# Score pass two beside pass one of the next sequence, and the latent norm folded into the weights

## The edit

Both softmax attentions get a class of their own. Pass two of sequence k stands beside pass one of sequence k+1: the slots are made in pairs, a slot of each pass, with pass one always in half 0 of `S` and pass two in half 1. The slots are ordered so that the two of a pair use different heads, and thus different 64-row halves. Their products are issued alternately. `QS`, `KS` and `V` have three buffers in place of two, and the maxima are added into `QS` itself. The stack is made and copied by halves, all copies on ScalarE, which also takes the copy of V from VectorE. The pipeline runs four more steps per stage with parts of the work.

In the latent attention the mean, gamma and beta go into weights of 128 rows, made once: rows of x are scaled by the latent's reciprocal deviation, transposed, and multiplied by `ck` and `wv`. V's bias goes into the output's bias. The preparation runs at the start, for the latent one inside the routed layer ahead of it.

```diff
-        self.QS = sb("QS", [P, 2, G, L], F32R)
-        self.KS = sb("KS", [P, 2, G, L], F32R)
-        self.QM = sb("QM", [P, G, L], F32R)
-        self.V = sb("V", [P, 2, T, NH, ROWS])
+        self.QS = sb("QS", [P, 3, G, L], F32R)
+        self.KS = sb("KS", [P, 3, G, L], F32R)
+        self.V = sb("V", [P, 3, T, NH, ROWS])
...
+class SoftAttention:
+    PASS1 = ((0, 0), (0, 1), (1, 0), (1, 1), (1, 2), (0, 2))
+    PASS2 = ((0, 0), (0, 1), (0, 2), (1, 0), (1, 1), (1, 2))
+
+    def steps(self, step):
+        for k in range(-3, B + 2):
+            step(k)
...
+    def pe(self, pe):
+        def stack(s):
+            pe.wait_ge(e["hi"].sem, e["hi"].at(s))
+            pe.wait_ge(e["lo"].sem, e["lo"].at(s))
+            if has(s - 3):
+                pe.wait_ge(e["ctx"].sem, e["ctx"].at(s - 3))
+            for j in range(2):
+                for h in range(2):
+                    if j:
+                        pe.wait_ge(e["st"].sem, e["st"].at(s, h + 1))
+                    for g in (2 * h, 2 * h + 1):
+                        out = c.A[:, h, (g % 2) * L:(g % 2 + 1) * L]
+                        pe.matmul(out, c.spread[:, 2 * j, g, :], c.hi[:, j, :], start=True, stop=False)
+                        mm = pe.matmul(out, c.spread[:, 2 * j + 1, g, :], c.lo[:, j, :], start=False, stop=True)
+                    mm.then_inc(e["st_ps"].sem, 1)
...
+        def products(slot, lhs, rhs, pr, u, diagonal, n):
+            width, tile = (L, diagonal) if u < 2 else (P, 1 - diagonal)
+            g = 2 * u + n if u < 2 else n
+            for b in range(2):
+                r = 2 * pr + b
+                rows = slice(r * ROWS, (r + 1) * ROWS)
+                right = rhs[rows, g, :] if u < 2 else rhs[rows, g, tile * P:(tile + 1) * P]
+                mm = pe.matmul(slot[:, b, n * width:(n + 1) * width], lhs[rows, g, tile * P:(tile + 1) * P], right,
+                               start=False, stop=True, skip_group_check=True)
+            return mm
+
+        def pair(s1, n1, s2, n2):
+            one, two = has(s1), has(s2)
+            (pr1, u1), (pr2, u2) = self.PASS1[n1], self.PASS2[n2]
+            if one:
+                if n1 == 0:
+                    pe.wait_ge(e["st"].sem, e["st"].at(s1))
+                if n1 > 0:
+                    pe.wait_ge(e["rmax"].sem, e["rmax"].at(s1, n1))
+                elif has(s1 - 1):
+                    pe.wait_ge(e["rmax"].sem, e["rmax"].at(s1 - 1))
+                masks(c.S[:, 0], u1, c.mask_q, 1)
+            if two:
+                if n2 < 2:
+                    pe.wait_ge(e["qm"].sem, e["qm"].at(s2, n2 + 1))
+                if n2 > 0:
+                    pe.wait_ge(e["probs"].sem, e["probs"].at(s2, n2))
+                elif has(s2 - 1):
+                    pe.wait_ge(e["probs"].sem, e["probs"].at(s2 - 1))
+                masks(c.S[:, 1], u2, c.mask_k, 0)
+            count1, count2 = (2 if u < 2 else G for u in (u1, u2))
+            for n in range(max(count1, count2)):
+                if one and n < count1:
+                    mm = products(c.S[:, 0], c.QS[:, s1 % 3], c.KS[:, s1 % 3], pr1, u1, 1, n)
+                    if n == count1 - 1:
+                        mm.then_inc(e["p1"].sem, 1)
+                if two and n < count2:
+                    mm = products(c.S[:, 1], c.KS[:, s2 % 3], c.QS[:, s2 % 3], pr2, u2, 0, n)
+                    if n == count2 - 1:
+                        mm.then_inc(e["p2"].sem, 1)
...
+        def step(k):
+            new, later = k + 2, k + 3
+            pair(k + 1, 0, k - 1, 4)
+            if has(k):
+                maxima(k)
+            if has(new):
+                if self.latent:
+                    scaled_transposes(new)
+                else:
+                    projection(new, 0)
+            pair(k + 1, 1, k - 1, 5)
+            if has(new):
+                if self.latent:
+                    projection(new, 0)
+                projection(new, 1)
+            if has(k - 2):
+                output(k - 2)
+            pair(k + 1, 2, k, 0)
+            if has(k - 1):
+                weighted(k - 1, 1)
+            pair(k + 1, 3, k, 1)
+            if has(k - 1):
+                out_transposes(k - 1)
+            if has(new):
+                values(new)
+            if has(later):
+                x_transposes(later)
+            pair(k + 1, 4, k, 2)
+            if has(new):
+                stack(new)
+            if has(later) and self.latent:
+                latent_rows(later)
+            pair(k + 1, 5, k, 3)
+            if has(k - 1):
+                ctx_transposes(k - 1)
+            if has(k):
+                weighted(k, 0)
...
+    def act(self, act):
+        def step(k):
+            new, later = k + 2, k + 3
+            if has(k - 1):
+                weights(k - 1, 4)
+            if has(new) and self.latent:
+                scaled_copy(new)
+            if has(k - 1):
+                weights(k - 1, 5)
+            if has(k):
+                weights(k, 0)
+            if has(k - 1):
+                o_copy(k - 1, 1)
+            if has(k):
+                weights(k, 1)
+            if has(new):
+                round_hi(new)
+                v_copy(new)
+            if has(later):
+                x_copy(later)
+            if has(k):
+                weights(k, 2)
+            if has(new):
+                stack_copies(new)
+            if has(k):
+                weights(k, 3)
+            if has(k - 1):
+                ctx_copy(k - 1)
+            if has(k):
+                o_copy(k, 0)
+            if has(later) and self.latent:
+                scaled_rows(later)
...
+    def dve(self, dve):
+        def step(k):
+            new, later = k + 2, k + 3
+            if has(k + 1):
+                row_max(k + 1, 0)
+            if has(k):
+                add_max(k)
+            if has(k + 1):
+                row_max(k + 1, 1)
+            if has(new):
+                turn(new, 0)
+            if has(k + 1):
+                row_max(k + 1, 2)
+            if has(new):
+                turn(new, 1)
+                add_turned(new)
+            if has(k - 2):
+                residual(k - 2)
+            if has(k + 1):
+                row_max(k + 1, 3)
+            if has(k - 1):
+                context(k - 1)
+            if has(new):
+                round_lo(new)
+            if has(k + 1):
+                row_max(k + 1, 4)
+            if has(later) and self.latent:
+                latent_norm(later)
+            if has(k - 2):
+                norm_stats(c, e, dve, k - 2)
+            if has(k + 1):
+                row_max(k + 1, 5)
+                max_columns(k + 1)
+            if has(k - 2):
+                norm_write(c, e, dve, k - 2)
...
+        self.following.prepare_pe(pe)
+        self.following.prepared(pe)
...
+        self.following.prepare_dve(dve)
...
-        w1["wqk"] = [w1["wq"], w1["uk"]]
+        w1["wqk"] = [w1["wq"], w1["ck"]]
...
-        phases = [("l0", Attention(c, "rope0", "rope", 0, w0)), ("moe0", Routed(c, "moe0", 0, routed)),
-                  ("l1", Attention(c, "latent1", "latent", 1, w1)), ("l1", ChannelMix(c, "mix1", wm)),
+        phases = [("l0", SoftAttention(c, "rope0", "rope", 0, w0)), ("moe0", Routed(c, "moe0", 0, routed)),
+                  ("l1", SoftAttention(c, "latent1", "latent", 1, w1)), ("l1", ChannelMix(c, "mix1", wm)),
```

More of the change, by code:

```diff
@@ L1493, in __init__ @@
         c, hidden = self.c, w["hidden"]
-        stacks = [t[:].rearrange("p n g l -> p (n g l)") for t in (c.QS, c.KS)]
+        stacks = [t[:, 0:2].rearrange("p n g l -> p (n g l)") for t in (c.QS, c.KS)]
         each = 2 * G * L // hidden
         self.w1_hi = [stacks[x // each][:, (x % each) * hidden:(x % each + 1) * hidden] for x in range(NE)]
-        self.w1_lo = [w["w1_lo"][:, x * hidden:(x + 1) * hidden] for x in range(NE)]
+        spare = [t[:, 2].rearrange("p g l -> p (g l)") for t in (c.QS, c.KS)]
+        half = G * L // hidden
+        self.w1_lo = [spare[x // half][:, (x % half) * hidden:(x % half + 1) * hidden] for x in range(NE)]
         self.hi_made, self.lo_made = c.sem(f"w1_hi_{layer}"), c.sem(f"w1_lo_{layer}")
@@ L2285, in build @@
         w0 = dict(wqk_both=sb("wqk0", [P, 2, 2, P]), wv=sb("wv0", [P, P]), wo=sb("wo0", [P, P]),
-                             bqk=sb("bqk0", [P, 2, 2]), bv=sb("bv0", [P, P]), bo=sb("bo0", [P, P]))
+                             bqk=sb("bqk0", [P, 2, 2]), bvc=sb("bvc0", [P, 1]), bvb=c.rot[:, 0, 0:P], bo=sb("bo0", [P, P]))
         w0["wqk"] = [w0["wqk_both"][:, 0], w0["wqk_both"][:, 1]]
@@ L2289, in build @@
             load("l0", dst[:], d[name])
-        load("l0", w0["bv"][:], row("bv0"))
+        load("l0", w0["bvc"][:], d["bv0"].rearrange("(p o) -> p o", o=1))
         load("l0", w0["bo"][:], row("bo0"))
         w1 = dict(wq=sb("wq1", [P, 2, P]), uk=sb("uk1", [LAT, 2, P]), uv=sb("uv1", [LAT, P]),
[L2294 to L2298, removed]
-        w1["wqk"] = [w1["wq"], w1["uk"]]
```

(31 more changed lines are left out.)

325 lines of the change are left out of this document (added).

## What the kernel has to compute

```python
# first attention (rotary); x is (16, 256, 128)
q = (x @ wq_w + wq_b).reshape(b, l, NH, HD)
k = (x @ wk_w + wk_b).reshape(b, l, NH, HD)
v = (x @ wv_w + wv_b).reshape(b, l, NH, HD)
q = apply_rope(q, pos, ROPE_BASE)
k = apply_rope(k, pos, ROPE_BASE)
...
scores = jnp.where(causal, scores, jnp.finfo(scores.dtype).min)
attn = jax.nn.softmax(scores, axis=-1)
ctx = jnp.einsum('bnqk,bnkh->bnqh', attn, v)
...
return ctx @ wo_w + wo_b

# second attention (latent)
q = (x @ W_q).reshape(...)
lat = x @ W_dkv                       # 32 columns
mu = jnp.mean(lat, axis=-1, keepdims=True)
var = jnp.mean(jnp.square(lat - mu), axis=-1, keepdims=True)
lat = (lat - mu) * jax.lax.rsqrt(var + LN_EPS) * ln_gamma + ln_beta
k = (lat @ W_uk).reshape(...)
v = (lat @ W_uv).reshape(...)
# then rotation of q and k, causal softmax and output as above, without biases
```

## Baseline

| what | value |
|---|---|
| median time of 3 runs | 1913.97 us (1908.39 to 1917.0) |
| span of the profiled execution | 1902.6 us |
| PE (TensorE matmul) busy | 1564.3 us, 82% |
| PEld (TensorE weight load) busy | 1160.9 us, 61% |
| DVE (VectorE) busy | 1043.9 us, 55% |
| ACT (ScalarE) busy | 714.9 us, 38% |
| POOL (GpSimd) busy | 303.7 us, 16% |
| chain that ended last, PE's share | 67% |
| chain, DVE's share | 14% |

### Profiler output for the unedited kernel

One profiled execution on the slowest core, in us unless ns is written; L12 is line 12 of the kernel. 1 busy time (PEld: TensorE's weight loads), 2 busy tenths in 40 slices (PEclk: granted clock), 3 DMA queues, 4 the chain that ended last, 5 costly groups with the idle time before them and its releaser, 6 DMA issues.

```text
span 1902.6 us, 34189 instructions
## 1 busy us (share of the span) xinstructions
PE 1564.3 (82%) x12532; PEld 1160.9 (61%) x12532; DVE 1043.9 (55%) x2878; ACT 714.9 (38%) x1275; POOL 303.7 (16%) x585
## 2 busy tenths in 40 slices
PE   5999999980466149899999999748999799999977
PEld 3666666660366126565656565436666599998667
DVE  4677777724244335555555555483444366665766
ACT  0344443321122113332333333435767455554332
POOL 0000010004322620000000000140111111111333
PEclk7999999955799656867686867687999899999989
DMA  9000000000111100000000000000000000000001
GB/s 312 25 1 1 2 2 1 2 1 28 48 45 45 45 9 1 1 1 1 1 1 1 1 1 1 1 1 1 2 2 2 1 1 2 2 2 2 1 12 34
DMA packets 32884, 30.45 MB, mean 16 GB/s; under 512 B 4736, under 2 KB 29520, under 8 KB 32080
## 3 DMA queue, kind: packets, MB, share of 16 engines
q1 hardware_dynamic: 30672, 24.08, 4.0%
q0 software_dynamic: 2048, 4.20, 0.7%
HBM read 18.05 MB, written 10.22 MB: 15 GB/s over the span
## 4 chain that ended last, share of the span: by engine, by line
PE 67%; DVE 14%; issue 5%; POOL 5%; ACT 4%; DMA 3%; SPq 1%; POOLq 0%; DVEq 0%; ACTq 0%
PE S L368 11%; PE O L1627 6%; PE O L438 6%; PE S L354 4%; PE A L342 4%; PE S L357 4%; PE A L323 3%; PE A L343 3%; ACT probs L652 3%; DMA xin<-moe_rows 3%; DVE nm L842 3%; PE O L442 3%; DVE nm L839 2%; PE O L2042 2%; PE O L396 2%
## 5 line engine op out<-in xcount | busy, mean ns | idle before, releaser
L652 ACT ACTIVATE probs<-S 128x1024 f32<-128x1024 f32 x288 | 291.1, 1026 | 249.4 <-PE S L368 243.8
L839 DVE TENSOR_REDUCE nm<-S 128x4 f32<-128x1024 f32 x128 | 150.5, 1215 | 104.2 <-PE S L368 104.0
L171 POOL TENSOR_TENSOR ve<-mv,eps 128x2 f32<-128x2 f32 x112 | 26.0, 232 | 1110.9 <-DVE mv L163 1110.9
L1695 ACT ACTIVATE probs<-S,eb 128x256 f32<-128x256 f32 x256 | 107.7, 473 | 118.6 <-PE S L1611 118.6
L438 PE MATMUL O<-probs,V 128*32 128x256 f32 x1536 | 135.7, 429 | 4.8 <-ACT probs L652 3.4
L1627 PE MATMUL O<-ew,probs 128*128 128x128 f32 x1024 | 138.6, 278 | 0.3 <-ACT probs L1695 0.2
L659 ACT COPY OT<-O 128x512 f32<-128x512 f32 x96 | 56.3, 587 | 209.0 <-PE O L442 209.0
L368 PEld LDWEIGHTS S<-QM,KS 32*128 32x128 f32 x1024 | 88.7, 227 | 72.5 <-issue 72.5
L342 PE MATMUL A<-hi,spread 128*128 128x256 f32 x384 | 120.2, 340 | 15.1 <-DVE lo L818 9.0
L368 PE MATMUL S<-QM,KS 32*128 32x256 f32 (+1 forms) x1024 | 129.3, 358 | 0.0
L1627 PEld LDWEIGHTS O<-ew,probs 128*128 128x128 f32 x1024 | 125.5, 192 | 5.2 <-ACT probs L1695 3.5
(11 more groups left out here) (328 smaller groups left out, 3334.6 us busy)
## 6 DMA issues: line engine op xcount, KB each, us to landing
ew<-in_w SPq DMA_DIRECT2D x2, 2048.0 KB
moe_rows<-zeros SPq DMA_DIRECT2D x1, 2944.0 KB, 13.2
xin<-moe_rows SPq DMA_DIRECT2D x23, 128.0 KB, 2.3
ew<-in_w SPq DMA_DIRECT2D x2, 1024.0 KB
out<-X SPq DMA_DIRECT2D x16, 128.0 KB, 1.8
moe_made<-ctx_sb SPq DMA_DIRECT2D x12, 128.0 KB, 1.9
moe_made<-ctxT SPq DMA_DIRECT2D x11, 128.0 KB, 1.8
probs<-in_spread SPq DMA_DIRECT2D x1, 1024.0 KB, 4.9
```

Source lines behind the costliest of these rows:

```text
L652: act.activation(c.probs[:, n].rearrange("p b g l -> p b (g l)"), c.S[:, n % 2], ACT.Exp if soft else ACT.Tanh, scale=self.scale).then_inc ...
L839: dve.tensor_reduce(c.nm[:, 1, 2 * pr:2 * pr + 2, 2 * u:2 * u + 2], slot.rearrange("p b (g k) -> p b g k", g=2), AX.X, ALU.max, negate=Tru ...
L1695: act.activation(w["h"][:, x % 2, j], c.S[:, x % 2, bank, col:col + L], ACT.Relu, bias=w["b1"][:, x * self.NJ + j:x * self.NJ + j + 1]).th ...
```

## Forecast, written ahead of the run

The prediction took TensorE to bound both attentions, busy 94 and 92 of 100 us. It summed 1914 - 38 (rotary) - 80 (latent) + 16 (filling and draining) = 1812 us, and said 1800 us for a latent clock staying high, range 1735 to 1870.

## On the chip

Faster: a run takes 12.9% less time than it did.

The kernel after takes 1667.72 us (median of 4 runs, 1665.57 to 1670.65) beside 1915.49 us for the kernel before (1908.39 to 1918.5): a ratio of 0.8708, 95% interval 0.8686 to 0.873.

A forecast was written before the change was run, and what follows sets the result against it.

The forecast's parts named there:

- the latent term: Latent stage: same new order, no small 32-row products, fewer stalls; step 28.6 to 23.6 us, counting part of the gain, 80 us less.
- its own case of a full clock: Latent stage at full clock: a step of 20.5 us, 8 us less, so 130 us would go.
- The rotary term: Rotary stage: pairing the score slots cuts the step from 22.2 to about 19.8 us, 38 us for 16 sequences.
- The mechanism of the pair: Score slots: masks add up, products on opposite halves run together, one wait; 0.95 us for two, not 1.48; six save some 3 us.
- what was said to stay hidden: Each pair's wait for one row maximum (1.22 us) and one exponential (1.02 us), behind 1.4 us or more of other TensorE work.
- The wait for ScalarE's copies inside the stack: Stack made by halves: TensorE waits about 0.5 us for ScalarE's copies, taken off the pairs' saving of some 3 us.
- filling and draining: Ends of each stage, where one pass runs alone: longer by roughly 8 us a stage, 16 us added.
- The feared other side: Single-buffered slots: TensorE waits on maxima, rotary clock falls too, step 27 us, latent gains nothing, about 1990 us; chance of slower 0.08.

## Looking back

### Why the prediction was wrong

The direction was right: faster, by doing pass one and pass two of two sequences in pairs. The size was not: 1800 us were forecast from 1914, and the kernel takes 1667.72 us beside 1915.49, a ratio of 0.8708 (0.8686 to 0.873).

The main cause of the measured outcome is the latent attention: its 15 steps from the first to the last sequence fell from 31.7 to 18.95 us each, 191 of the 234 us between the two profiled executions. Two things share this about equally. About 6.4 us of the 12.75 us a step came with TensorE's clock, 0.73 of full on average in that stage before and 0.99 after, and with 128-row in place of 32-row products: when the old order got these products and three unread projections a step, its clock rose to 1.00, the step fell to 25.3 us and the kernel took 1812.07 us. The unread projections ran in waits and cost nothing: from the fifth score slot to the maxima it took 5.24 us with them and 5.23 us without. The other 6.3 us come from the rest of the change. With the slots of a pair issued one after the other in the new kernel, the latent step was 21.5 us: 2.5 us are the pairing, and 3.8 us, from 25.3 to 21.5, everything else in the new kernel, its order of work above all. Some 2.8 of these 3.8 us are waits that are gone: TensorE was idle for 1.9 us a step in the one run and 0.5 in the other, and the unread projections filled another 1.4 us of waiting.

The step of the prediction that failed is the latent term, "23.6 us a step and 80 us":

- The step before was read as 28.6 us, from 14 maxima in a 200 us stretch. First to last over all 16 sequences gives 31.7 us. A stretch of 6.3 steps can hold seven of something. That is 3.1 us a step, 47 us.
- A step of 20.5 us at full clock was estimated; it is 18.95 us. 23 us in all.
- On top of that 3.1 us a step were held back for a clock that might stay low. It did not: another 47 us.

Even its own case of a full clock, 130 us in place of 80, would have given 1762 us and was 94 us too slow.

The rotary term was too small as well: 38 us forecast, 65 us measured, 22.85 to 18.5 us a step, with the clock at 0.98 to 0.99 in both. The mechanism of the pair was right and its price nearly so: two slots take 0.96 us where 0.95 was forecast, and issuing the slots one after the other made the step 2.4 us longer, where the prediction had some 3 us. Half of it is the two slots' products running on opposite halves of the array: with both slots on the same half the kernel took 1707.54 us and the steps were 1.2 us longer. The other half came with issuing both slots' masks and then both slots' products: masks over 128 rows and products over 32 change places once per pair in place of twice, and in one pair that change was worth 0.30 us. The prediction left out that TensorE waited for row maxima in the old rotary step, 14.1 us in 15 steps, which the new order mostly hides: with the slots issued apart but in the new order the step was 20.9 us, still 1.9 us below the old one. Of this 1.9 us 0.9 are idle time of TensorE (21.6 of 342 us before, 7.7 of 314 us in that run). What makes up the other 1.0 was not taken apart.

Of what was said to stay hidden, the exponentials do, although each half of the score memory serves one pass alone. The maxima do nearly: TensorE waited 6.9 us for them in the 284 us of the new latent stage. The wait for ScalarE's copies inside the stack is 0.49 us a step, as forecast, and filling part of it gave nothing that the runs could resolve. The parts outside the 15 steps grew by 23 us where 16 were forecast for filling and draining (4.9 before the first rotary maxima, 11.3 between the stages, 6.5 behind the latent ones). The preparation of the weights lies in them too, and how much of the 23 us is the one or the other was not measured.

The feared other side, a low clock in the rotary stage, did not come: it stayed at 0.98 to 1.00. The chance of it was argued from waits for maxima, and there are fewer of them now, 6.3 us in place of 14.1 us.

The clock before had two causes, shown by taking them away one by one. With 128-row stand-ins for the 32-row products with the latent, the old kernel's latent clock rose from 0.74 to 0.87, and the kernel took 1837.24 us. With two unread projections where TensorE waits for the maxima it rose to 0.88, 1858.38 us, and with three 0.87. The stand-ins and three unread projections together gave 1.00. In the new order even 32-row products left it at 1.00, at 1686.26 us, so folding the norm into 128-row weights was not needed for the clock there. It saved 1 us a step, most of it in the four projections, which took 2.50 us with 32-row ones among them and 1.83 us without.

### What to carry to other kernels

When a stage's granted clock is below full, look for the short thin stretch just before each fall, and price the stage at full clock as a case of its own: a stage can be 93% busy and still do its work in half speed for half of the time. Measure a step by first and last of something that happens once a step, not by counting in a stretch of a few steps. Put small-row matmuls next to each other, on different rows of the array, and change between them and full ones as seldom as possible. An added piece of work costs nothing only where the engine waits anyway, so compare the time between two fixed points with and without it before subtracting it.

### What the runs showed of the hardware

- Adding work made the kernel faster: 0.92 us of unread projections a step, run in waits, took the old kernel from 1915 to 1858 us, because the clock of the stage rose from 0.74 to 0.88. A third projection beside them gave nothing more (0.87, 1865.13 us).
- The same filler over 32 rows lifted the clock to only 0.78 and the kernel took 1897.81 us, with TensorE busy for 322 of 340 us against 314 with the wide one. Busy time in a profile doesn't tell these apart.
- Moving one projection, half as much work, into the thin stretch, from just behind it, did next to nothing (0.77, 1910.96 us).
- With two unread projections a step the fall of the clock moved: in the step looked at it was at 1.00 until after the key products over 32 rows (891.41 us) and at 0.50 from 895 us on. With 128-row products in their place, and three unread projections, it stayed at 1.00 behind the same wait of 0.79 us.
- Key and value products over 32 rows among 128-row matmuls made the new latent step 1 us longer than over 128 rows, at full clock in both, though they have as many columns. Going from 128-row masks to 32-row products and back once more cost 0.30 us in one pair of slots (1.50 beside 1.20 us).
- Products of two slots on opposite halves of the array overlap whether they are issued in turn or slot by slot: 18.5 us a rotary step in both. On the same half two slots took 1.20 us in place of 0.96 us.
